# Cross attentions of a twelve-stage decoder: output turn and projection issued ahead of the turned maxima

**Trace summary.** How to read it: one execution, slowest core, us unless ns; L and a number is a source line. 1 busy time by engine, 2 the same in 40 slices (tenths; PEclk the granted TensorE clock), 3 DMA queues, 4 the chain that set the end, 5 groups by cost and what they waited for, 6 DMA issues and landing times. The chain is left out here.

```text
span 1288.0 us, 24654 instructions
## 1 busy us (share of the span) xinstructions
PE 1090.4 (85%) x9386; PEld 708.9 (55%) x9387; DVE 767.9 (60%) x2041; ACT 662.2 (51%) x1389; POOL 329.3 (26%) x337
## 2 busy tenths in 40 slices
PE   6998786788899877789869867987899988888998
PEld 3565554455656533367446636866344444576776
DVE  4566657686754487968886695566353465462211
ACT  2565354453532254886786563554766352354342
POOL 1333300134000046555465520230000045600000
PEclk9999997699999976979969985988999988899999
DMA  8000000200000000000000000080568510000000
GB/s 316 1 2 1 3 3 1 101 1 1 3 1 1 1 0 1 1 2 2 1 1 2 1 1 2 1 365 2 108 125 181 117 18 1 2 3 1 1 1 17
DMA packets 18324, 44.76 MB, mean 35 GB/s; under 512 B 4992, under 2 KB 8096, under 8 KB 17568
## 3 DMA queue, kind: packets, MB, share of 16 engines
q1 hardware_dynamic: 18208, 43.20, 11.7%
HBM read 42.41 MB, written 0.79 MB: 34 GB/s over the span
## 5 line engine op out<-in xcount | busy, mean ns | idle before, releaser
L223 POOL TENSOR_TENSOR norm_rstd<-norm_var,norm_power 128x4 f32<-128x4 f32 x24 | 24.6, 1025 | 309.6 <-DVE norm_var L216 309.6
L954 ACT ACTIVATE L_xattn_pT<-banks 128x512 f32<-128x512 f32 x128 | 69.0, 598 | 64.3 <-PE banks L829 64.3
L1022 DVE TENSOR_REDUCE L_xattn_top<-banks 128x4 f32<-128x512 f32 x128 | 79.5, 683 | 34.8 <-PE banks L798 34.5
L1668 DVE TENSOR_TENSOR L_ffn_a<-L_ffn_a,L_ffn_share 128x512 f32<-128x512 f32 x64 | 39.8, 685 | 60.1 <-DMA L_ffn_share<-L_ffn_shares 56.4
L1895 ACT ACTIVATE L_ffn_aT<-banks,L_ffn_shift 128x512 f32<-128x512 f32 x64 | 43.3, 687 | 58.9 <-PE banks L1847 57.3
L1582 PE MATMUL banks<-L_ffn_a,region_a 128*128 128x512 f32 x136 | 67.5, 601 | 5.2 <-DVE L_ffn_a L1668 5.2
L1908 DVE SCALAR_TENSOR_TENSOR x<-banks,L_ffn_combine,x 128x128 f32<-128x128 f32 x64 | 18.0, 344 | 88.5 <-PE banks L1858 88.5
L1573 PE MATMUL banks<-hT,region_a 128*128 128x512 f32 x136 | 68.3, 608 | 0.0
L1858 PEld LDWEIGHTS banks<-region_b,L_ffn_aT 128*128 128x128 f32 x512 | 59.4, 192 | 6.7 <-issue 6.7
L502 ACT ACTIVATE L_attn_p<-banks,L_attn_shift 128x129 f32<-128x129 f32 x128 | 45.4, 368 | 34.0 <-DVE L_attn_shift L555 34.0
L1737 PE MATMUL banks<-hT,region_a 128*128 128x512 f32 x128 | 59.6, 609 | 1.3 <-PEq L78 1.3
(11 more groups left out here) (557 smaller groups left out, 2888.6 us busy)
## 6 DMA issues: line engine op xcount, KB each, us to landing
L_ffn_share<-L_ffn_shares SPq DMA_DIRECT2D x32, 512.0 KB, 10.3
region_b<-in_L_ffn SPq DMA_DIRECT2D x1, 6216.0 KB, 29.7
region_a<-in_L_ffn SPq DMA_DIRECT2D x1, 4416.0 KB, 13.5
region_b<-in_L_attn SPq DMA_DIRECT2D x1, 3150.5 KB, 10.3
region_a<-in_L_ffn SPq DMA_DIRECT2D x1, 3080.5 KB, 16.4
region_b<-in_L_attn SPq DMA_DIRECT2D x1, 1633.5 KB, 9.4
region_b<-in_L_xattn SPq DMA_DIRECT2D x1, 835.0 KB, 7.7
w_tables<-in_tables SPq DMA_DIRECT2D x1, 832.0 KB, 11.7
```

Of the source, the lines that this page charges most:

```text
L954: nc.scalar.activation(pT[:, n % 2, 4 * i:4 * i + 4, :], rows_of(flip[i][:], 4), ACT.Exp, scale=scale).then_inc(exped, 1)
L1022: nc.vector.tensor_reduce(top[:, 32 * i + 24:32 * i + 28], rows_of(score[i][:], 4), X, ALU.max).then_inc(topped, 1)
L1668: nc.vector.tensor_tensor(a[:, k % AHEAD, :], a[:, k % AHEAD, :], share[:, batch % RING, j, :], ALU.mult).then_inc(weighed, 1)
```

**Starting point.**

- time, median of 3 executions: 1293.94 us (1293.71 to 1302.33)
- the profiled execution: 1289.78 us, span 1288.0 us
- mean granted clock of TensorE: 0.914 of full
- busy: PE, DVE, ACT, POOL: 85%, 60%, 51%, 26% of the span
- turned maxima (L854): 32 instructions; TensorE idle before 29 of them, 13.4 us in all, until VectorE's maxima
- output turn (L850): 32 instructions; ScalarE's copy to oT waited for 23 of them, 13.1 us in all
- projection (L862): 48 instructions, two for one sequence

**Task.**

```python
def _L1_xattn_ref(q, k, v, wq_w, wq_b, wk_w, wk_b, wv_w, wv_b, wo_w, wo_b):
    B, T, D, H = (2, 256, 128, 16)
    DH = D // H
    b, t, d = q.shape
    wq = (q @ wq_w.T + wq_b).reshape(b, t, H, DH)
    wk = (k @ wk_w.T + wk_b).reshape(b, t, H, DH)
    wv = (v @ wv_w.T + wv_b).reshape(b, t, H, DH)
    scores = jnp.einsum('bthd,bshd->bhts', wq, wk) / jnp.sqrt(jnp.float32(DH))
    probs = jax.nn.softmax(scores, axis=-1)
    attn = jnp.einsum('bhts,bshd->bthd', probs, wv)
    attn = attn.reshape(b, t, d)
    return attn @ wo_w.T + wo_b
```

**Change tried.** In each step of the loop TensorE issues the output turn of k-3 and the projection of k-4 directly behind the mix of k-2, and the turned maxima of k behind them; before, the turned maxima came first. The waits in front of each and the other engines' programs stay as they are.

```diff
                 if 0 <= k - 2 < B:
                     mix_values(k - 2)
-                if k < B:
-                    turn_top(k)
                 if 0 <= k - 3 < B:
                     turn_out(k - 3)
                 if 0 <= k - 4 < B and out_weight is not None:
                     project(k - 4)
+                if k < B:
+                    turn_top(k)
                 if carries and k == B + 1:
                     ahead.turn(pe, 0, score[2])
                 if 0 <= k - 2 < B:
```

**Outcome.** The edit hardly moved the run time (-0.31%).

| | before | with the change |
|---|---|---|
| median of 19 executions each | 1294.05 us (1291.42 to 1302.33) | 1290.58 us (1284.29 to 1298.68) |
| ratio | | 0.9969, 95% interval 0.9955 to 0.9983 |
| profiled execution, its span | 1289.78 us, 1288.0 us | 1290.58 us, 1288.8 us |
| mean granted clock in it | 0.914 | 0.912 |

A forecast was written before the change was run, and what follows sets the result against it. The prediction took the ring of scores, maxima, turned maxima and q_top to bound the loops. Gains of 1.2 us less 0.2 us lost gave -1.0 us, 1293.0 us, with a range of 1289.0 to 1296.5 us.

The forecast's parts named there:

- The ring and the free time on TensorE: Cross-attention loops: scores, maxima, their turn, q_top and next scores form one ring; TensorE idles 0.41 us before the turn.
- The gain of a step: Four steps in each of three layers: oT comes sooner, q_top alone releases the scores; 0.1 us each, 1.2 us.
- The masked layer: Fourth layer: projection waits for exponentials, turn slips 0.1 to 0.2 us against 0.1 us won; 0.2 us lost.
- The ends of the loops: Tails of the loops, steps 8 to 11: they keep their order, and no gain was counted.
- The sum: Whole kernel: -1.2 us gained and 0.2 us lost make -1.0 us, 1293 us.
- The way to the other side: All layers with a projection: exponentials run late, each turn of the maxima slips 0.2 us; 2.4 us, 1296 us.

**Why the prediction was right in direction and too small in size.**

**Main cause.** In these loops the maxima of a sequence are turned and added to its queries (q_top), and the next sequence's scores wait for q_top. A step is the time from one turned maxima to the next. From the fifth sequence on the scores wait for ScalarE's copy of an output turn too (oT). Before the change that output turn was issued behind the turned maxima, the copy ended 0.10 us after q_top, and it released the scores. With the change it ends 0.25 to 0.56 us before q_top, and q_top alone releases them: the gap from q_top to the scores fell from 0.21 to 0.05 us, in the fourth layer, which has a mask for each sequence, from 0.32 to 0.05 us. The rest of the ring, from the scores' first load to the end of the next q_top, was 4.43 us in the second layer and 5.21 us in the fourth, before the change and with the output turn alone ahead; the projection ahead as well made it 4.46 and 5.47 us. A second copy of 0.17 us ahead of oT lengthened steps 4 to 6 by 0.17 us in the kernel before (once 0.14 us), and those of the second and third layers by nothing in the changed one. With the output turn alone ahead of the turned maxima the four loops took 167.29 us together, with the projection alone ahead 174.2 us (without a stretch at the lower clock), against 170.87 us before and 168.59 us with both.

**The ring and the free time on TensorE: right.** The prediction read that scores, maxima, turned maxima and q_top form a ring in which TensorE has room. In the second and third layers the ring lost only 0.03 us by what was put ahead of the turned maxima: with the output turn alone ahead a step took 4.48 us, with the projection too 4.51 us.

**The gain of a step: right in kind, its size too small and its count too high.** The prediction took 0.1 us, the distance from the end of q_top to the end of oT. But a wait that is met last is followed by a delay of its own: the scores came 0.11 us after oT, and come 0.05 us after q_top now. The right reading was the whole gap, 0.21 us, less the 0.05 us that remain, 0.16 us. It could be taken from the kernel before: its steps 2 and 3, whose scores don't wait for oT, took 4.48 us in the second layer, and steps 4 to 7 took 4.64 us. In the fourth layer step 3 took 5.26 us and steps 5 to 7 5.54 us. With the output turn alone ahead, steps 5 to 7 took just these 4.48 and 5.26 us.

The prediction counted four such steps in a layer; there were three. In step 4 the scores came 0.18 us after q_top with the change, although oT had been ready for 0.4 to 0.7 us. There the wait for q_top is no longer the last in TensorE's queue: in the changed kernel's second layer q_top ended at 327.44, a record with two further waits follows at 327.54, and the weights load at 327.62. So step 4 gained 0.03 us from the output turn in the second layer (4.61 us with it alone ahead, 4.64 before). In the first layer steps 4 to 7 went from 4.86, 4.87, 4.84 and 5.15 to 4.81, 4.67, 4.67 and 4.67 us. Step 7 gave 0.48 us alone, since there the output turn had been issued 0.42 us behind the turned maxima and oT had ended 0.41 us after q_top; the prediction didn't have that. In the first three layers the steps up to the last turned maxima gave 1.63 us, where 1.2 us had been forecast. That the two are as near as this is in part luck: the size was too small and the count too high.

**The masked layer: the balance right by luck, both its sides too small.** The prediction set 0.1 us won against 0.1 to 0.2 us lost in a step. It was 0.27 us against 0.27 us, and steps 5 to 7 went from 5.54 to 5.52 us. The first of them with a projection, step 4, grew by 0.23 us, and steps 4 to 7 lost 0.17 us together, where 0.2 us had been forecast: two errors of the same size cancelled, and the loss came in one step and not in four. The gain is larger here, because behind the wait for oT TensorE's queue held another, for the mask. The records of the queue have the first (L774) at 1140.98, the second (L778) at 1141.10 and the weight load at 1141.17, all behind oT's end at 1140.95. Those of the kernel before, by line:

```profile
L774 PEldq EVENT_SEMAPHORE  x16: 51/51/51, 159.2 to 1146.5; - x16
```

The Trainium skill, page "Perfetto Trace Analysis", section "Identifying Dependency Chains", says that an instruction that waits for several engines may have event-semaphore instructions put ahead of it. The trace agrees: 16 of them stand at L774, of 51 ns each, one for each of the four last scores in four layers. The loss is the projection's issue, which has to wait for the second exponential, and that ends only when the last maximum does (1139.26 and 1139.28): q_top began 0.70 us after the last maximum in place of 0.43 us. With the projection left behind the turned maxima a step of this layer took 5.26 us, and the loop 45.16 us in place of 46.23 us.

**The ends of the loops: wrong.** The prediction counted nothing for the part behind step 7, since the order there stays. It fell by 0.26, 0.09, 0.25 and 0.24 us, 0.84 us in all, over a third of the loops' gain; counted from the start of q_top, by 0.25, 0.04, 0.20 and 0.19 us, 0.68 us in all. ScalarE copies oT between the two halves of the exponentials; with the turn ahead the second half starts sooner, and behind step 7 no new scores cover it. That this half is the cause is argued and not shown. Two runs fit: with the scores' wait for oT put off but the copy as late as before, the part stayed at 7.8 to 8.0 us, and with a second copy it grew by 0.33 us in the kernel before. The 0.04 us of the second layer isn't explained by it.

**The sum.** Forecast were -1.0 us. The loops show -2.28 us: -0.97, -0.33, -0.33 and +0.19 us up to the last turned maxima, and -0.84 us behind them. The measured time fell by 0.31%, 4.0 us, with an interval of 2.2 to 5.8 us; the loops' 2.28 us lie at its edge. What else there may be isn't shown: outside the loops the two profiles differ by the granted clock (5.4 us more at the lower level in the changed kernel's), and there the changed kernel's is 3.1 us longer. The mis-sized terms are the release of the scores and, put at nothing, the ends of the loops.

**The way to the other side** was that the projection comes late in all layers. It didn't happen in the second and third: there the second exponential ended 0.22 us ahead of the last maximum (342.12 and 342.34). Put ahead alone, without the output turn, the projection did make the kernel slower (1.0034 of before, 1.0006 to 1.0061).

**What to carry to other kernels.**

Where a product waits for two producers that end within 0.1 us of each other, read the gain of making one early from the gap between the other's end and the product's start, less the gap that remains where only that one is awaited, and not from the distance of the two ends. Look first for steps of the same loop that don't have the wait; here they gave the size of the gain in advance. Count the waits that stand in the queue behind the one met last; here the gap was shortest where the one met last stood last. When two instructions move ahead of a critical one, judge each by its own waits: here the output turn was free and gave all of the gain in the loops, and the projection brought nothing and cost 1.1 us in the masked layer.

**What the hardware showed beyond what was expected.**

- Four products on 32 rows each are loaded 7 ns apart (343.942, 343.948, 343.955, 343.962). With the wait for oT moved from ahead of the first product to ahead of the second, the whole group still came behind oT in the second and third layers, 0.08 us after it; in the first layer the first load came ahead of oT's end (165.39 and 165.44) and the others behind it. What makes the difference stays open.
- In the queue of TensorE a further wait behind the one met last took about 0.11 us (1140.98 to 1141.10). Waits that stood ahead of the one met last, and had been met, showed none: 0.05 us from q_top to the scores with the mask as without it. Where q_top's own wait had one more record behind it, in step 4, it was 0.18 us.
- In the first layer step 7 was longer than step 6 by 0.31 us in the kernel before. The output turn was issued there 0.42 us behind the turned maxima (172.98 and 173.40), where other steps have 0.1 to 0.2 us. The same step was longer, by 0.20 to 0.31 us, in each of the three variants that leave the output turn behind the turned maxima: it is bound to the place and not to the execution. With a second copy in the changed kernel two steps elsewhere were longer by 0.28 and 0.33 us. The cause stays open.
